# Decoder layer on eight cores: small constants first, x in two pieces, and the first projection in the order of its splits

## What was changed

x is loaded in two pieces: slices 0 and 1 on ScalarE's queue behind the small constants (which were first on SyncE's queue), slices 2 and 3 on SyncE's queue between the weights of pair 0's first and second head. The second piece is made high by ScalarE. Pair 0's Q projection has an order of its own, `project_first`, with a wait ahead of each group of products; its low weights are split head by head. G of pair 0 gets a PSUM bank of its own (`misc`) and goes ahead of the pair's scores, and `mix(0)` goes behind Q of pair 1. Two decays instead of five stand ahead of the first weights on ScalarE, and the run on ones has 48 matmuls instead of 44. On VectorE small constants go behind V's split, and `mask(1)` ahead of the split of G of pair 2.

```diff
-DECAYS_BEFORE = 5
-WARM_UP = 44
+WARM_UP = 48
+DECAYS_FIRST = 2
...
-            return ot[:, :] if (p, j) == (0, V) else pj[:, j % 2, :]
+            return {(0, V): ot[:, :], (0, G): misc[:, :]}.get((p, j), pj[:, j % 2, :])
...
+                if n == 0:
+                    sp.dma_start(xt[:, 2:KT, :], x_t[:, 2:KT, :]).then_inc(x_rest_in, 16)
                 if n:
                     sp.dma_start(part(p, j), w_pairs[p, :, j, :, :]).then_inc(raw_in[n % RAW_SLOTS], 16)
...
-            sp.dma_start(small[:, :], small_consts).then_inc(small_in, 16)
             sp.dma_start(part(0, Q)[:, 0, :], w_pairs[0, :, Q, 0, :]).then_inc(first_in, 16)
...
+            def project_first():
+                bank = projection_bank(0, Q)
+                hi, lo = parts(0, Q)
...
+                pe.wait_ge(first_hi_ok, 1)
+                pe.wait_ge(x_hi_ok, 1)
+                products(hi, x_hi, 0, (0, 1))
+                pe.wait_ge(x_split, 1)
+                products(hi, x_lo, 0, (0, 1))
+                pe.wait_ge(x_hi_rest, 1)
+                products(hi, x_hi, 0, (2, 3))
+                pe.wait_ge(first_lo_ok, 1)
+                products(lo, x_hi, 0, range(KT))
+                pe.wait_ge(w_hi_ok, 1)
+                products(hi, x_hi, 1, range(KT))
+                pe.wait_ge(x_split, 2)
+                products(hi, x_lo, 0, (2, 3))
+                products(hi, x_lo, 1, range(KT))
+                pe.wait_ge(w_split, 1)
+                products(lo, x_hi, 1, range(KT)).then_inc(projected, 1)
...
+            project_first()
             for p in range(PAIRS):
-                project(p, Q)
+                if p:
+                    project(p, Q)
+                if p == 1:
+                    mix(0)
...
                 project(p, K)
-                if p < LAST:
+                if p == 0:
+                    project(0, V)
+                    project(0, G)
+                    scores(0)
+                elif p < LAST:
                     project(p, V)
...
-            act.dma_start(xt[:, :, :], x_t).then_inc(x_in, 16)
+            act.dma_start(small[:, :], small_consts).then_inc(small_in, 16)
+            act.dma_start(xt[:, 0:2, :], x_t[:, 0:2, :]).then_inc(x_in, 16)
...
-            for h in range(DECAYS_BEFORE):
+            for h in range(DECAYS_FIRST):
                 decay(h)
             act.wait_ge(first_in, 16)
             fn(parts(0, Q)[0][:, 0, :], part(0, Q)[:, 0, :], ACT.Copy).then_inc(first_hi_ok, 1)
+            act.wait_ge(x_rest_in, 16)
+            fn(x_hi[:, 2:KT, :], xt[:, 2:KT, :], ACT.Copy).then_inc(x_hi_rest, 1)
             split_hi(0, Q)
...
-            v.tensor_copy(x_hi[:, :, :], xt[:, :, :]).then_inc(x_hi_ok, 1)
+            v.tensor_copy(x_hi[:, 0:2, :], xt[:, 0:2, :]).then_inc(x_hi_ok, 1)
             dve.wait_ge(x_hi_ok, 1)
-            tt(x_lo[:, :, :], xt[:, :, :], x_hi[:, :, :].bitcast(F32), ALU.subtract).then_inc(x_split, 1)
+            tt(x_lo[:, 0:2, :], xt[:, 0:2, :], x_hi[:, 0:2, :].bitcast(F32), ALU.subtract).then_inc(x_split, 1)
+            first, first_hi, first_lo = part(0, Q), *parts(0, Q)
+            dve.wait_ge(first_hi_ok, 1)
+            tt(first_lo[:, 0, :], first[:, 0, :], first_hi[:, 0, :].bitcast(F32), ALU.subtract).then_inc(first_lo_ok, 1)
+            dve.wait_ge(x_hi_rest, 1)
+            tt(x_lo[:, 2:KT, :], xt[:, 2:KT, :], x_hi[:, 2:KT, :].bitcast(F32), ALU.subtract).then_inc(x_split, 1)
+            dve.wait_ge(w_hi_ok, 1)
+            tt(first_lo[:, 1, :], first[:, 1, :], first_hi[:, 1, :].bitcast(F32), ALU.subtract).then_inc(w_split, 1)
+            for j in (K, V):
+                split_w(0, j)
             ts(normw_half[:, :], normw, 0.5, None, ALU.mult).then_inc(dve_const, 1)
...
-            for j in range(PROJ):
-                split_w(0, j)
+            split_w(0, G)
```

More of the change, by code:

```diff
@@ L26 @@
 PROJ = 4
+XT_CUTS = 2
 RAW_SLOTS = 7
@@ L178, in decoder_layer @@
         raw_in = [sem(f"raw_in{s}") for s in range(RAW_SLOTS)]
-        x_in, xr_in, ctx_in, small_in = sem("x_in"), sem("xr_in"), sem("ctx_in"), sem("small_in")
+        x_in, x_rest_in = sem("x_in"), sem("x_rest_in")
+        xr_in, ctx_in, small_in = sem("xr_in"), sem("ctx_in"), sem("small_in")
         wf_in = [sem(f"wf_in{c}") for c in range(CHUNKS)]
@@ L183, in decoder_layer @@
         dve_const, decay_exp, decays_ok = sem("dve_const"), sem("decay_exp"), sem("decays_ok")
-        x_hi_ok, x_split, w_split = sem("x_hi_ok"), sem("x_split"), sem("w_split")
+        x_hi_ok, x_hi_rest, x_split, w_split = sem("x_hi_ok"), sem("x_hi_rest"), sem("x_split"), sem("w_split")
         w_hi_ok, w_hi_dve = sem("w_hi_ok"), sem("w_hi_dve")
-        first_in, first_hi_ok = sem("first_in"), sem("first_hi_ok")
+        first_in, first_hi_ok, first_lo_ok = sem("first_in"), sem("first_hi_ok"), sem("first_lo_ok")
         wo_hi_ok, wo_split = sem("wo_hi_ok"), sem("wo_split")
@@ L318, in _ @@
                     sp.dma_start(xr[:, :, :], x_rows).then_inc(xr_in, 16)
-                    sp.wait_ge(x_split, 1)
+                    sp.wait_ge(x_split, XT_CUTS)
                     sp.dma_start(xt[:, :, :], ctx_t).then_inc(ctx_in, 16)
@@ L333, in wait_first, with products @@
                 if m == 0:
[L334 to L341, removed]
-                    pe.wait_ge(w_split, j + 1)
+                    pe.wait_ge(w_hi_dve, j)
+                elif m == 2:
+                    pe.wait_ge(w_split, j + 1)
+            def project_first():
+                bank = projection_bank(0, Q)
+                hi, lo = parts(0, Q)
+                done = [0]
+                def products(w, x, head, kts):
+                    for kt in kts:
+                        last = mm(bank[:, head * SEQ:(head + 1) * SEQ], w[:, head, kt * P:(kt + 1) * P], x[:, kt, :],
+                                  start=done[0] == 0, stop=done[0] == 6 * KT - 1)
+                        done[0] += 1
+                    return last
+                pe.wait_ge(first_hi_ok, 1)
[14 more added lines that the diff above has]
+                products(lo, x_hi, 1, range(KT)).then_inc(projected, 1)
             def project(p, j, halves=range(2)):
@@ L352, in project @@
                     pe.wait_ge(w_split, n + 1)
-                if n > V:
+                if n > G:
                     pe.wait_ge(evacuated, n - 1)
@@ L362, in project @@
                         wait_first(j, m)
-                    if p == 0 and j == Q and (m, half, kt) == (0, 1, 0):
-                        pe.wait_ge(w_hi_ok, 1)
                     w, x = products[m]
@@ L472, in _ @@
                         outputs(p - 1, (0,))
-                    elif p:
+                    else:
                         outputs(p - 1)
@@ L756, in _ @@
             fn(parts(0, Q)[0][:, 0, :], part(0, Q)[:, 0, :], ACT.Copy).then_inc(first_hi_ok, 1)
+            act.wait_ge(x_rest_in, 16)
+            fn(x_hi[:, 2:KT, :], xt[:, 2:KT, :], ACT.Copy).then_inc(x_hi_rest, 1)
             split_hi(0, Q)
-            for h in range(DECAYS_BEFORE, HEADS):
+            for h in range(DECAYS_FIRST, HEADS):
                 decay(h)
@@ L1026, in _ @@
                     cut_decays(2, HEADS)
+                if p == 1:
+                    mask(p)
                 if more:
@@ L1032, in _ @@
                     ternarise(c, h)
+                if p > 1:
+                    mask(p)
                 if p:
-                    mask(p)
                     split_wo(p)
```

## The program it belongs to

```python
qkv = silu(x @ Wqkv.T)                 # per head: q, k, v
scores = (q @ k.T) * decay             # causal, exp(-slope * distance)
out = rmsnorm(scores @ v) * norm_w
out = sigmoid(x @ Wg.T) * out @ Wo.T
x = layernorm(x + out)                 # then a WKV stage and a ternary FFN
```

## Where the time went without the edit

| | us |
|---|---|
| median of 3 runs | 205.48 (205.36 to 206.29) |
| profiled execution | 205.45 |
| its span on the slowest core (core 1) | 203.4 |
| spans of all cores | 200.6 to 203.4 |
| TensorE busy, share of the span | 187.8 (92%) |
| VectorE busy | 149.9 (74%) |
| ScalarE busy | 123.9 (61%) |

### One profiled run, no edit

The page is one execution under the profiler, slowest core; times in us unless marked ns, Lnnn a source line. Parts: engine busy times, 40 slices in busy tenths (PEclk is TensorE's granted clock), DMA queues, the critical chain, the costliest instruction groups (busy, mean ns, idle before and its releaser), DMA issues. The chain is left out here.

```text
span 203.4 us, 3874 instructions; the slowest of 8 cores (200.6 to 203.4 us)
## 1 busy us (share of the span) xinstructions
PE 187.8 (92%) x1515; PEld 167.8 (83%) x1515; DVE 149.9 (74%) x244; ACT 123.9 (61%) x204; POOL 25.4 (12%) x39
## 2 busy tenths in 40 slices
PE   7399999999999999999999999999977789999870
PEld 7399999999899899999989999999843377787630
DVE  0596985823848998968715989873689898976983
ACT  4696548527999919977699982563661575324200
POOL 5000000020002002002001000101262712001111
PEclk9999999999999999999999999999999999999998
DMA  5999999999997765995993000000000000000011
GB/s 114 250 307 332 363 335 321 357 347 326 336 263 238 253 208 174 271 332 211 296 325 153 3 0 0 2 3 0 0 3 0 0 0 3 0 3 2 3 52 52
DMA packets 7937, 31.72 MB, mean 156 GB/s; under 512 B 1008, under 2 KB 1008, under 8 KB 6896
## 3 DMA queue, kind: packets, MB, share of 16 engines
q1 hardware_dynamic: 7776, 30.96, 47.0%
q10 hardware_dynamic: 144, 0.52, 1.1%
HBM read 30.95 MB, written 0.52 MB: 155 GB/s over the span
## 5 line engine op out<-in xcount | busy, mean ns | idle before, releaser
L372 PE MATMUL pj<-x_hi,w_hi 128*128 128x256 f32 x192 | 53.1, 296 | 3.2 <-ACT w_hi L756 3.2
L372 PE MATMUL pj<-x_lo,w_hi 128*128 128x256 f32 x192 | 51.6, 288 | 0.0
L372 PE MATMUL pj<-x_hi,w_lo 128*128 128x256 f32 x192 | 51.3, 286 | 0.0
L923 DVE TENSOR_TENSOR w_lo<-raw,w_hi 128x1024 fp32r<-128x1024 f32 x32 | 39.1, 1251 | 10.0 <-ACT w_hi L722 9.8
L372 PEld LDWEIGHTS pj<-x_hi,w_hi 128*128 128x128 f32 x192 | 36.0, 197 | 3.4 <-issue 3.4
L372 PEld LDWEIGHTS pj<-x_lo,w_hi 128*128 128x128 f32 x192 | 36.1, 197 | 0.0
L372 PEld LDWEIGHTS pj<-x_hi,w_lo 128*128 128x128 f32 x192 | 35.7, 195 | 0.0
L722 ACT ACTIVATE w_hi<-raw 128x1024 fp32r<-128x1024 f32 (+1 forms) x29 | 29.2, 1036 | 0.0
L1294 POOL TENSOR_TENSOR sq_sum<-sq_sum,sq 128x512 f32<-128x512 f32 x6 | 7.8, 1294 | 116.5 <-ACT sq L684 116.5
L970 DVE SCALAR_TENSOR_TENSOR tern<-wf,thr,tern 128x1024 f16<-128x1024 f32 x16 | 20.3, 1278 | 2.6 <-ACT tern L738 2.6
L738 ACT ACTIVATE tern<-wf,thr 128x1024 f16<-128x1024 f32 x16 | 17.9, 1143 | 0.0
(11 more groups left out here) (195 smaller groups left out, 385.8 us busy)
## 6 DMA issues: line engine op xcount, KB each, us to landing
raw<-w_pairs SPq DMA_DIRECT2D x39, 512.0 KB, 9.7
wf<-w_ffn SPq DMA_DIRECT2D x8, 1024.0 KB, 10.1
xt<-x_t ACTq DMA_DIRECT2D x1, 512.0 KB, 6.0
raw<-w_pairs SPq DMA_DIRECT2D x2, 256.0 KB, 7.1
xr<-x_rows SPq DMA_DIRECT2D x1, 512.0 KB, 14.4
xt<-ctx_t SPq DMA_DIRECT2D x1, 512.0 KB, 16.4
out<-y_out SPq DMA_DIRECT2D x2, 256.0 KB, 2.0
small<-small_consts SPq DMA_DIRECT2D x1, 20.0 KB, 3.4
```

Of the source, the lines that this page charges most:

```text
L372: last = mm(bank[:, half * SEQ:(half + 1) * SEQ], a, b, start=i == 0, stop=i == len(order) - 1)
L923: tt(lo, part(p, j), hi.bitcast(F32), ALU.subtract).then_inc(w_split, 1)
```

## Timing with the edit

Change in run time: -0.34%.

The changed kernel took 204.47 us (median of 20 runs, 204.08 to 205.41); the kernel before, run beside it, 205.31 us (20 runs). The ratio is 0.9966, with a 95% interval of 0.9953 to 0.9979: 0.34% or 0.70 us faster. The profiled execution of the changed kernel took 205.41 us, at the slow end of its own runs, so its slowest core shows how the gain gets lost more than how it comes. Two runs of 220 us, one of the kernel before and one of the changed kernel with 66 matmuls on ones, were in a slower state, with a lower clock on some cores, and are left out of the ratios.

A forecast was written before the change was run, and what follows sets the result against it. TensorE was taken to bound the kernel where the change acts. An earlier start of 1.1 us, worth 1.3 us at the end, less 0.25 us of stall, gave about 1.1 us: 205.5 - 1.1 = 204.4 us, range 203.0 to 205.5.

The forecast's parts named there:

- TensorE bounds the kernel and the start carries through to the end: From the first projection, TensorE's slices stay full until about 125 us, so every microsecond at the start reaches the end.
- the factor of 1.2: Start to end, from cores 6 and 1: 2.3 us of start worth 2.8 us of end, so 1.1 us gives 1.3 us.
- The first product near 8.2 us on the slowest core: Start of the first projection: 256 KB less ahead of the first matmul, which starts 1.1 us earlier, near 8.2 us.
- Stalls of about 0.5 us in the first projection: First projection: TensorE stands some 0.5 us until the rest of x is copied, about 9.2 us.
- Half speed costs what it cost: First matmuls at twice the later pitch: that cost stays, and the stall among them costs about 0.25 us of work.
- The way to a slower end: Late rest of x delays the second head's copy and VectorE splits; key projection about 1.1 us later, 206.6 us; slower: 0.10.

The follow-up runs named there:

- the variant that has the same program up to there: Changed kernel with G of pair 0 in pj behind the scores, its mix behind G, pair 1's mask at its old place: 204.57 us, ratio 0.9956.

## Review

### Why the prediction came out as it did

The prediction was 204.4 us, from a gain of 1.1 us on 205.5 us. Measured were 204.47 us against 205.31 us in the same runs, by the ratio (0.9966) a gain of 0.70 us. Direction and range (203.0 to 205.5 us) held. The outcome lies within 0.5%, to which it gave 0.37 and not the larger chance: the gain was sized more than half as large again as it was.

**The main cause.** The time is that of the slowest of eight cores. What differs between cores is when their first product starts and how long they then run at half speed; after the K projection nothing changed by more than 0.3 us. The change brought the late cores forward and left the average one almost where it was: over 20 runs the slowest core spans 202.5 us in the mean, against 203.2 us over 33 runs of the kernel before, while the mean of the eight cores went from 201.6 to 201.4 us. Two parts of the change make the gain together.

- The earlier data. In all five traces that have x in two pieces and this order of loads the latest first product stands at 8.15 to 8.33 us; in the two traces of the old loads at 9.32 and 8.97 us. With x loaded in one piece again, and all else as changed, it stood at 9.50 us and the kernel took 206.43 us, 0.5% more than the kernel before. That variant has the weights ahead of x, as the changed kernel has, so it says what the two pieces are worth there, not that the other loads' order is worth nothing.
- The order of the first projection. With the old order put back alone the first product stood at 7.66 to 8.15 us and the time was still 205.68 us, 0.18% more than before: on the slowest core TensorE stood 1.05 us for the second head's weights, which now land behind the rest of x.

The reordering behind it (a bank for G, the later mix, the earlier mask) did nothing that can be seen: with it undone the kernel took 204.57 us. How much the four more matmuls on ones give stays open: with 44 instead of 48 the changed kernel took 205.01 us, ratio 0.9976 (0.9954 to 0.9997), an interval that takes in the whole gain of the change and almost none of it. That only two decays stand ahead of the first weights was not tried alone; in the traces with x in two pieces ScalarE had made these weights high half a microsecond or more before the first product, which waited for x.

**TensorE bounds the kernel and the start carries through to the end.** Right, but the factor of 1.2 was not. The prediction took 2.3 us of start to be worth 2.8 us of end, from two cores, and multiplied by it. From the V projection on it is one for one: in the trace of the kernel before every core's span is the start of pair 0's V projection plus 186.2 us. The extra half microsecond of the two cores was a longer stretch at half speed, 7.83 us from first product to V on one, 7.34 us on the other. The factor added 0.2 us to the forecast, half of what it was too large by; without it the same terms give 0.85 us, against 0.70 us measured. (The slices of TensorE stay full until about 147 us, not 125 us; nothing hangs on it.)

**The first product near 8.2 us on the slowest core.** Right: 8.25 us on the slowest core, 8.33 us on the latest. But the reason was in part luck. The prediction moved the landing of the weights forward, as if they still came last, and had the second piece of x come near 8.6 us. The first weights were there by 4.9 to 5.9 us, the second piece of x by 6.2 to 7.5 us, and the last to land on all cores was the first piece, which had ScalarE's queue almost to itself while SyncE's queue had three transfers under way at the same time. By the Trainium skill (DMA: Bandwidth & Descriptors, "Issuing engines are not separate DMA queues") transfers that several engines start run on the same 16 DMA engines and interleave; the trace fits that, with two pieces issued at 1.24 and 1.25 us on two queues and first used at 7.29 and 7.68 us. Loading the first piece first of all on SyncE's queue was not tried.

**Stalls of about 0.5 us in the first projection.** Right in size, for another wait. At full speed the new order takes 6.37 us from the first product to V and the old one 5.83 to 6.05 us on the cores where it did not wait for the second head's weights, so the small waits cost 0.3 to 0.5 us. Most of it is one wait for VectorE's low part of x and not for its second piece, whose copy was done before 8.2 us: on the core at full speed the first two matmuls began at 7.60 us and the first that needs the low part at 8.23 us, 0.63 us for what takes 0.24 us.

**Half speed costs what it cost.** This is the step that failed: it held in the mean of the cores, and not on the core that sets the time. The prediction let the cost of the half-speed matmuls stay, and let them absorb half of the stall, so that 0.25 us was left of it. In the mean of the eight cores the time from first product to V did rise by 0.22 us, from 7.42 to 7.64 us, and to 7.62 us in the trace of the variant that has the same program up to there. On the slowest core it rose by 0.76 us, from 7.83 to 8.59 us, while one core came through at full speed in 6.37 us. So in the two profiled executions 1.0 us of earlier first product came down to 0.3 us at the V projection (17.15 to 16.84 us). The other runs show how often: in four of the 20 runs of the changed kernel one core read a mean granted clock of 0.972, as the slowest core here did, and these four are the slowest, 205.17 to 205.41 us; the other 16 took 204.08 to 204.80 us.

What the prediction missed most is that this cost can be taken away. The run of matmuls on ones is a fixed number and not a fixed time: on the slowest core its 48 ran partly at full speed, were over at 5.41 us, and left TensorE idle for 2.84 us, after which the granted clock read 0.50 for 6 us. With 66 matmuls on ones instead of 48 the same first product (7.71 to 8.28 us) was followed by 6.36 to 6.43 us on every core, and the kernel took 203.05 us, ratio 0.9884: by the ratios 1.7 us less than with 48, over twice what the change itself gave. Whether it is the shorter idle time or the longer run that does it was not separated; in the kernel before with 66, two cores stood 1.9 and 2.1 us and still ran at full speed. By the Trainium skill (TensorE: Matmul & The Clock Gate, "Part 1: The HAM clock gate") the low clock is the default, activity releases it, and at which matmul that happens differs from run to run; the traces fit that, with 6.37 to 8.59 us for the same 48 matmuls on the eight cores of one execution.

The same edit in the kernel before gave 203.22 us, ratio 0.9896. With the clock kept up the two kernels cannot be told apart: the change then still brings the latest V projection from 14.93 to 14.65 us, but in the mean its small waits make it later, 14.40 us against 14.03 us.

**The way to a slower end** (the rest of x lands late, holds up the copy of the second head's weights and with it the K projection) did not come about as such: the rest of x was early. Its neighbour did, in the variant with the old order, where TensorE stood 1.05 us for the second head's weights.

### What to carry to other kernels

With several cores, look at the start of each core's first real work and at the spread, not at the mean alone: here the mean start moved by less than 0.1 us and the time fell by 0.70 us. Before rearranging loads for a microsecond at the start, see whether the engine comes out of its wait at full speed; one number, the length of the run of dummy matmuls, was worth 1.0% in the kernel before, and the whole rearrangement 0.34%. Size such a run by the time it must cover at full speed, since a fixed count ends early on just those cores whose clock rises early: 48 ended at 5.41 to 6.57 us, 66 at 6.98 to 7.65 us. A run that is too long holds up the first product; on three cores of the kernel before, 66 already lasted until the data were there, and longer runs were not tried.

### What the runs showed of the hardware

- Of two transfers of 256 KB issued within 0.01 us of each other, at 1.24 to 1.25 us, on SyncE's and ScalarE's queue, the one on ScalarE's queue was used later on all eight cores, by 0.25 to 0.83 us, though SyncE's queue had other transfers ahead and behind.
- How long TensorE stood idle does not alone decide whether its first products run at full speed. In the kernel before with 66 matmuls on ones core 7 stood from 6.87 to 8.97 us, 2.1 us, and took 5.96 us to V, full speed; in the changed kernel with 44 core 4 stood 1.17 us and took 8.78 us. The two had not done the same before: the 66 of the one took 5.60 us, 0.08 us each, so some ran at full speed, the 44 of the other 4.87 us, 0.11 us each. Nor does that alone decide: on core 7 of the changed kernel the 48 took 5.30 us, 0.11 us each as well, and its first products then ran at full speed. What decided stays open; with 66 on ones none of 16 cores showed the long stretch at half speed.
- The record of the granted clock does not always show it. Core 1 of the kernel before reads 1.00 from 10 to 12 us (us of the stretch; busy time and count of PE, PEld, DVE, ACT, POOL; granted clock, DMA share, GB/s):

```profile
10.00:12.00 2.00, 2.00 (x11) 2.00 (x10) 1.97 (x3) 2.00 (x6) 0.00 (x0) 1.00 0.99 287
```

  Yet it did 11 matmuls in these 2 us, as cores at 0.50 do, where 19 go at full speed. The number of matmuls is the surer reading, and a count of cores by their granted clock misses some. The Trainium skill (TensorE: Matmul & The Clock Gate, "Part 1: The HAM clock gate") warns that the clock events in a trace have been seen to be unreliable, and on this core they were.
